# Second layer norm, queries and first context norms of a cross attention moved into its programs and the passes before it

**Trace summary.** How to read it: one execution, slowest core, us unless ns; L and a number is a source line. 1 busy time by engine, 2 the same in 40 slices (tenths; PEclk the granted TensorE clock), 3 DMA queues, 4 the chain that set the end, 5 groups by cost and what they waited for, 6 DMA issues and landing times. The chain is left out here.

```text
span 1300.3 us, 38106 instructions
## 1 busy us (share of the span) xinstructions
PE 1129.7 (87%) x15980; PEld 769.9 (59%) x15980; DVE 905.0 (70%) x1734; ACT 742.1 (57%) x1025; POOL 837.2 (64%) x1235
## 2 busy tenths in 40 slices
PE   1999558999999999999999999997576978879775
PEld 1556444666666666666666666665444747366472
DVE  6788647878787877778787877766367363765632
ACT  1344434777777777777777777776323425353341
POOL 3465488887887878787887878740058284773720
PEclk9999768999999999999999999999986988989985
DMA  7200033223232323232232323110000000000000
GB/s 172 77 1 1 2 110 117 78 97 100 82 101 86 108 66 121 74 103 94 82 115 72 107 80 107 52 49 26 18 0 2 2 8 2 1 9 1 8 2 8
DMA packets 70407, 76.01 MB, mean 58 GB/s; under 512 B 21308, under 2 KB 64956, under 8 KB 70108
## 3 DMA queue, kind: packets, MB, share of 16 engines
q1 hardware_dynamic: 70236, 73.57, 18.0%
HBM read 32.89 MB, written 0.92 MB: 26 GB/s over the span
## 5 line engine op out<-in xcount | busy, mean ns | idle before, releaser
L976 DVE TENSOR_REDUCE tops_sb<-ps_b 112x2 f32<-112x1000 f32 x384 | 460.5, 1199 | 157.6 <-PE ps_b L826 154.7
L922 ACT ACTIVATE probs_sb<-ps_a 128x896 f32<-128x896 f32 x352 | 322.6, 917 | 117.6 <-PE ps_a L807 117.6
L798 PE MATMUL ps_d<-probs_sb,values_sb 128*32 128x112 f32 x6144 | 226.8, 265 | 1.0 <-ACT probs_sb L922 1.0
L826 PE MATMUL ps_b<-keys_sb,queries_sb 64*112 64x500 f16 x768 | 164.4, 419 | 17.1 <-DVE tops_sb L976 10.6
L217 POOL TENSOR_SCALAR context_sb<-context_sb,ln_sb 125x128 f32<-125x128 f32 x384 | 167.4, 455 | 7.6 <-POOL ln_sb L235 7.5
L798 PEld LDWEIGHTS ps_d<-probs_sb,values_sb 128*32 128x32 f32 x6144 | 134.1, 109 | 40.2 <-issue 6.7
L807 PEld LDWEIGHTS ps_a<-queries_sb,keys_sb 64*128 64x128 f16 x3072 | 124.6, 102 | 49.7 <-ACT probs_sb L922 9.0
L807 PE MATMUL ps_a<-queries_sb,keys_sb 64*128 64x112 f16 x3072 | 140.2, 209 | 6.2 <-ACT probs_sb L922 6.0
L854 PE MATMUL ps_c<-xs_t_sb,w_kv_sb 128*128 128x200 f32 (+1 forms) x384 | 127.2, 430 | 0.0
L863 PE MATMUL ps_c<-w_kv_sb,xs_t_sb 128*128 128x128 f32 x768 | 120.9, 295 | 5.3 <-ACT k_rows_sb L939 5.3
L741 POOL TENSOR_TENSOR k_split_sb<-k_rows_sb,k_split_sb 128x500 f16<-128x500 f32 x96 | 109.1, 1136 | 8.0
(11 more groups left out here) (254 smaller groups left out, 1853.8 us busy)
## 6 DMA issues: line engine op xcount, KB each, us to landing
keys_sb<-k_split_sb SPq DMA_DIRECT2D x288, 125.0 KB, 2.2
context_sb<-in_ctx SPq DMA_DIRECT2D x32, 750.0 KB
queries_sb<-q_split_sb SPq DMA_DIRECT2D x24, 112.0 KB, 5.8
keys_sb<-in_ones SPq DMA_DIRECT2D x3, 375.0 KB, 5.2
w_qk_sb<-in_w_qkv SPq DMA_DIRECT2D x1, 1024.0 KB, 11.5
queries_sb<-shift_sb SPq DMA_DIRECT2D x64, 1.8 KB
x_all_sb<-in_x SPq DMA_DIRECT2D x2, 448.0 KB
queries_sb<-in_zeros SPq DMA_DIRECT2D x8, 112.0 KB, 5.6
```

The source lines that it names most:

```text
L798: last = nc.tensor.matmul(o_bank[32 * (g % 4):32 * (g % 4) + 32, 112 * (g // 4):112 * (g // 4) + 112], values[r][:, k, g, :], probs[k % 2] ...
L826: last = nc.tensor.matmul(ps_b[0:2 * T, 512 * e:512 * e + 500], queries_of(b + d, e, g), keys[(r + d) % 3][64 * e:64 * e + 64, g, 500 * u: ...
L922: nc.scalar.activation(probs[s % 2][:].rearrange("p (e n) -> p e n", e=2), halves(ps_a[:, :]), ACT.Exp).then_inc(Q["probs_ready"], 1)
L976: nc.vector.tensor_reduce(tops[(b + d) % 2][:, :, n // 3, n % 3], ps_b[0:2 * T, :].rearrange("p (e n) -> p e n", e=2)[:, :, 0:500], axis=A ...
```

**Starting point.**

| what | before |
|---|---|
| time, median of 3 runs | 1302.47 us (1302.31 to 1303.64) |
| profiled execution: time, span | 1302.12 us, 1300.3 us |
| busy: TensorE, VectorE, ScalarE, GpSimd | 1129.7, 905.0, 742.1, 837.2 us |
| granted clock, 140 to 152 us, 152 to 165, 165 to 180, 180 to 195, 195 to 216 | 0.50, 0.76, 0.71, 0.52, 0.77 |
| TensorE busy in the same stretches | 2.17, 7.85, 9.12, 10.00, 17.30 us |
| statistics of one context on VectorE (L574, L1013) | 2.42 us |
| VectorE idle before the next pass's key widening (L594) | 0.97 us |
| one quarter of the queries: L500, L503, L635, L637 | 0.6, 1.23, 0.69, 1.09 us |
| load of the queries (L761), issue to landing, median | 5.8 us |

**Reference program.**

```python
x1 = layernorm(tgt, ln1)                       # 32 x 56 x 128, fp32
result = tgt + self_attention(x1)              # causal, 16 heads of 8
xq = layernorm(result, ln2)                    # the second layer norm
xs = layernorm(src, ln2)                       # the contexts, 32 x 1500 x 128
k2, v2 = split(xs @ ed_wkv)                    # keys and values, 16 heads of 8
q2 = xq @ ed_wq                                # the queries
wei2 = softmax(q2 @ k2.T * 128 ** -0.5)
result = result + (wei2 @ v2) @ ed_wproj + ed_bproj
result = result + relu(layernorm(tgt, ln3) @ ff_w1 + ff_b1) @ ff_w2 + ff_b2
# the second layer: one token from the mean of the context, causal attention of 16 heads of 64, gated MLP
```

**Change tried.** The self attention's block ends with its last sum. In its passes VectorE takes the statistics of contexts 0 and 1 and of the first twelve row tiles, and GpSimd sums and norms contexts 0 and 1. In the cross attention's programs the first quarter of the queries is made in passes -3 and -2, and the other three in pass -1, each as a turn, a product and two split halves, through PSUM ps_d; the normed rows and the turned rows lie in the third values and keys buffers, which are therefore cleared and filled later, in pass 0. The scans of sequence 0 alternate between ps_a and ps_b. The turns of pass -2 stand at step 8, in front of its scans. The sums of a context have two places in turn.

```diff
         def context_sums(pool, b, r):
 
             link, ends = chain(pool, sum_chain, b * 3, 3)
             rows = context[r]
-            link(nc.gpsimd.tensor_tensor(sums[:], rows[:, 0:6, :], rows[:, 6:12, :], ALU.add))
+            link(nc.gpsimd.tensor_tensor(sums[:, 0:6, :], rows[:, 0:6, :], rows[:, 6:12, :], ALU.add))
             link(nc.gpsimd.tensor_tensor(sums[:, 0:3, :], sums[:, 0:3, :], sums[:, 3:6, :], ALU.add))
             link(nc.gpsimd.tensor_tensor(sums[:, 0, :], sums[:, 0, :], sums[:, 1, :], ALU.add))
-            nc.gpsimd.tensor_tensor(sums[:, 0, :], sums[:, 0, :], sums[:, 2, :], ALU.add
+            nc.gpsimd.tensor_tensor(sums[:, KT // 2 + b % 2, :], sums[:, 0, :], sums[:, 2, :], ALU.add
                                     ).then_inc(Q["sums_ready"], 1)
             ends()
 
...
                                                     w_proj0[:], start=True, stop=True)
                         last.then_inc(S["sa_done"], 1)
-                    pe.wait_ge(A["r1_ready"], 1)
-                    for q in range(NIT):
-                        pe.wait_ge(A["z2_ready"], q + 1)
-                        for u in range(U):
-                            last = nc.tensor.transpose(banks[q][:, 128 * u:128 * u + 128], z[:, U * q + u, :], ident)
-                        last.then_inc(A["z2t_done"], 1)
-                    for q in range(NIT):
-                        pe.wait_ge(A["xq_ready"], q + 1)
-                        nc.tensor.matmul(banks[4 + q], w_q[:], xn[:, q, 0, :], start=True, stop=True).then_inc(A["q2_done"], 1)
 
                 @block.scalar
...
                         if i + 1 < NIT:
                             queries_out(i + 1)
-                    for q in range(NIT):
-                        act.wait_ge(A["z2t_done"], q + 1)
-                        nc.scalar.activation(xn[:, q, 0, :], banks[q], ACT.Identity, bias=cols[:, 3:4],
-                                             scale=cols[:, 2:3]).then_inc(A["xq_ready"], 1)
-                    for q in range(NIT):
-                        act.wait_ge(A["q2_done"], q + 1)
-                        nc.scalar.mul(q_halves[:, q, 0, :], banks[4 + q], float(C) ** -0.5).then_inc(A["q_high"], 1)
-                        act.wait_ge(A["q_high"], q + 1)
-                        for h in range(2):
-                            last = nc.scalar.activation(q_split[:, 2 * U * q:2 * U * q + 2 * U, 0, T * h:T * h + T],
-                                                        q_halves[:, q, 0, :].rearrange("p (b t) -> p b t", t=TP)[:, :, 0:T],
-                                                        ACT.Identity, scale=own_in_pair[:, h:h + 1])
-                        last.then_inc(A["q_high_out"], 1)
 
                 @block.gpsimd
...
-                    pool.wait_ge(Q["st_ready"], 1)
-                    pool.wait_ge(cleared, 2)
-                    context_deviation(pool, 0)
-                    pool.wait_ge(Q["stats_ready"], 1)
-                    pool.wait_ge(Q["sums_ready"], 1)
-                    context_normed(0)
+                        if i % 2 == 0:
+                            b = i // 2
+                            pool.wait_ge(context_in[b], 16)
+                            context_sums(pool, b, b)
+                        if i == 2:
+                            pool.wait_ge(Q["st_ready"], 2)
+                            pool.wait_ge(Q["z_ready"], 3)
+                            context_deviation(pool, 1)
+                        if i == 1:
+                            pool.wait_ge(Q["st_ready"], 1)
+                            pool.wait_ge(cleared, 2)
+                            context_deviation(pool, 0)
+                        if i % 2 == 1:
+                            b = i // 2
+                            pool.wait_ge(Q["stats_ready"], b + 1)
+                            pool.wait_ge(Q["sums_ready"], b + 1)
+                            context_normed(b)
 
                 @block.vector
...
-                    for k in range(KT):
-                        ins = nc.vector.bn_stats(st[:, k, :], context[0][:, k, :])
-                    ins.then_inc(Q["st_ready"], 1)
+                    row_link = link
+
+                    def context_counted(b):
+
+                        ve.wait_ge(context_in[b], 16)
+                        if b > 0:
+                            ve.wait_ge(Q["stats_ready"], b)
+                        for k in range(KT):
+                            ins = nc.vector.bn_stats(st[:, k, :], context[b][:, k, :])
+                        ins.then_inc(Q["st_ready"], 1)
+
+                    def rows_counted(first, end):
+
+                        for n in range(first, end):
+                            ins = nc.vector.bn_stats(stats[:, n, :], r1[:, n, :])
+                        row_link(ins)
+                        for n in range(first, end):
+                            ins = nc.vector.bn_aggr(meanvar[:, n, :], stats[:, n, :])
+                        row_link(ins)
                     for i in range(NIT):
                         wait = waiter1(ve, i)
...
+                        if i < 2:
+                            context_counted(i)
+                        else:
+                            rows_counted(2 * U * (i - 2), U * i)
+                        if i == NIT - 1:
+                            n = U * i
+                            rsqrt(ve, row_link, rstd[:, 0:n], meanvar[:, 0:n, 1], newton[:, 0:n], EPS0)
                         if i == NIT - 1:
                             rows_done(i)
                         ends()
-                    ve.sem_inc(A["r1_ready"], 1)
-                    link, _ = chain(ve, ln_rows, 17, 0)
-                    layernorm(z, r1, "z2_ready")
-                    for q in range(NIT):
-                        ve.wait_ge(A["q_high"], q + 1)
-                        link(nc.vector.scalar_tensor_tensor(q_halves[:, q, 1, :], banks[4 + q], float(C) ** -0.5, q_halves[:, q, 0, :],
-                                                            ALU.mult, ALU.subtract))
-                        nc.vector.tensor_tensor(q_split[:, 2 * U * q:2 * U * q + 2 * U, 1, :].rearrange("p b (h t) -> p b h t", h=2),
-                                                q_halves[:, q, 1, :].rearrange("p (b t) -> p b t", t=TP)[:, :, 0:T].unsqueeze(2).broadcast_to([128, 2 * U, 2, T]),
-                                                own_in_pair.unsqueeze(1).unsqueeze(3).broadcast_to([128, 2 * U, 2, T]),
-                                                ALU.mult).then_inc(A["q_low_out"], 1)
-
-
-
-
-
...
+            NG = NPAIR // U
+            spare_v = values[2][:].rearrange("p k g n -> p (k g n)")
+            spare_k = keys[2][:].rearrange("p g j -> p (g j)")
+            z2 = spare_v[:, 0:NPAIR * C].rearrange("p (n c) -> p n c", c=C)
+            xq = spare_k.bitcast(F32)[:, 0:NPAIR * 128].rearrange("p (q n) -> p q n", q=NG)
+            q_halves = [half[:, 4096:6144].rearrange("p (q a n) -> p q a n", q=2, a=2)
+                        for half in (spare_v.bitcast(F16), spare_k)]
+
+            def q_half(q, part):
+
+                return q_halves[q // 2][:, q % 2, part, :]
...
+            def turns(b, s):
+
+                at = (8, 8, 8) if b == -2 else TURN
+                return [u for u in range(3) if at[u] == s]
+
+            def scan_of(b, n):
+
+                return ps_a if b == 0 and n % 2 == 1 else ps_b
...
-                        norm = has(3) and b + 3 > 0
+                        norm = has(3) and b + 3 > 1
...
+                    def fill_keys(r):
+                        sp.dma_start(keys[r][3:128:PARTS, :, 0:J], dram["ones"]).then_inc(keys_filled[r], 16)
+                    fill_keys(0)
 
                     def load_queries(n):
 
+                        sp.wait_ge(A["q_high_out"], NQ * n // (2 * U) + 1)
+                        sp.wait_ge(A["q_low_out"], NQ * n // (2 * U) + 1)
                         for part, half in ((0, 0), (1, 1), (2, 0)):
                             sp.dma_start(queries[n % 2][part:128:PARTS, :, :, :],
                                          q_split[:, NQ * n:NQ * n + NQ, half, :]).then_inc(queries_in[n % 2], 16)
-                        sp.dma_start(queries[n % 2][3:128:PARTS, :, :, :], dram["zeros"]).then_inc(queries_in[n % 2], 16)
+                        if n > 0:
+                            sp.dma_start(queries[n % 2][3:128:PARTS, :, :, :], dram["zeros"]).then_inc(queries_in[n % 2], 16)
+
+                    sp.dma_start(queries[0][3:128:PARTS, :, :, :], dram["zeros"]).then_inc(queries_in[0], 16)
...
+                        if b % NQ == 0 and b >= 0 and has(NQ):
                             load_queries(b // NQ + 1)
+                        if b == 0:
+                            sp.wait_ge(A["q_high_out"], NG)
+                            sp.wait_ge(A["q_low_out"], NG)
+                            fill_keys(2)
...
+                                if b == -2 and u == 0:
+                                    load_queries(0)
```

(157 more changed lines are left out.)

13 lines of the change are left out of this document (removed).

**Effect.** The kernel now needs 1.0% less time.

The changed kernel takes 1291.06 us in the median of four runs (1286.93 to 1291.69) against 1302.44 us before (four runs): a ratio of 0.9900, 95% interval 0.9884 to 0.9916, so 11.4 us less. A second set of four runs, beside runs of the kernel before of its own, gave a ratio of 0.9892 (0.9862 to 0.9922).

A forecast was written before the change was run, and what follows sets the result against it. It took a serial chain, with no engine full, to bound the kernel where the change acts. Terms 19 - 2 + 2 + 2 - 3.5 - 1 = 16.5 us off 1302.5 gave 1286.0 us, range 1278 to 1292.

The forecast's parts named there:

- The serial end of the self attention goes: Between last self-attention sum and cross attention: starting the cross programs right behind the self attention takes about 19 us off.
- The passes of the self attention lose about 2 us net: Self-attention passes 0 to 2 each grow about 1.4 us from counting, less 2.42 us gone before pass 0.
- From cross start to first scan, about 2 us gained: Cross attention's start: 22.9 us becomes about 20 to 21; key splits come earlier, but first queries need norm, turn, product, splits.
- From first scan to first scores, 1.5 us lost: Cross attention's first scans: two PSUM pairs save about 2 us, three turns and products on TensorE cost 3 to 4.
- The feared other case: First nine scans each stall 2 us or more on queries' waits, low clock lasts: 1306 us; slower given chance 0.03.
- The late clearing shows 1 us: Clearing the third buffers later costs VectorE about 1.8 us once, of which some 1 us shows.

**Why the prediction was right in its direction and missed one term.**

The forecast was 1286.0 us, 16.5 us less, in a range of 1278 to 1292; the kernel takes 1291.06 us, 11.4 us less. Direction and range held, the range with luck: the time lies 0.9 us under its upper end, and the profiled execution of a second set, whose median is 1290.6 us, took 1295.46 us. Term by term, from the profiled runs (spans of 1300.3 and 1289.9 us):

- **The serial end of the self attention goes: right, 19 us forecast.** The second layer norm and the queries stood alone on the chain between the last sum and the cross attention, 143.77 to 165.27 us. That gap is now 0.52 us, 21.0 us less. This is the main cause of the gain.
- **The passes of the self attention lose about 2 us net: the term that was mis-sized.** The last sum ends 11.74 us later (155.51 against 143.77). This is why the gain is smaller than forecast. The forecast let each pass grow only by the added statistics less VectorE's idle time, and it had these parts nearly right: VectorE starts its key widening (the multiplication that spreads pair 0's keys over the heads, which TensorE's scores wait for) later by 1.27, 1.28 and 1.29 us (4.2 forecast, 3.84 found), and the first scores come 1.92 us earlier, since the statistics of context 0 no longer stand in front of pass 0 (2.42 forecast). It put two others at nothing. VectorE's widenings got slower by 0.68, 4.24 and 0.65 us, 5.57 in all, because GpSimd's widenings of the other pairs, which wait for the same keys, were already running. And TensorE, kept waiting (2.56, 6.13 and 2.56 us in front of the scores, against 0.62 before), ran at half speed behind the second and the third of these waits: the eight score products of pass 2 took 1.98 us instead of 1.09, while those behind the first wait still took 1.09. The slow stretches add 4.25 us: 0.89 in those score products; 0.45 in VectorE's wait for the scores at the end of pass 2; 0.78 and 1.11 in its waits for the last exponential in passes 2 and 3; and 1.02 in pass 0, whose first score products took 1.98 and 1.99 us in the two kernels and which now starts 1.92 us earlier, so that more of it lies in the slow start (read from the rows, not tested). 3.84 + 5.57 + 4.25 - 1.92 = 11.74.
- **That cause was tested.** With GpSimd's widenings made to wait for VectorE's, and nothing else changed, the two VectorE widenings took 1.29 us in pass 2 instead of 6.38, the cross attention started 8.7 us earlier and the time was 1284.37 us (ratio to before 0.9850, against 0.9900 and 0.9892 for the change). With the statistics put into VectorE's own wait for the last exponential and the root of context 0 one pass earlier, passes 1 to 3 took 26.76, 26.77 and 27.14 us, as before the change, and the time was 1279.85 us (0.9803). With only the norm of context 0 moved away from the keys of pass 2 the widening took 2.81 us and the time was 1287.8 us (0.9862).
- **What the Trainium skill says of it.** Its page "SBUF — State Buffer", section "Who interferes with whom", says that a VectorE tensor_tensor with both inputs in SBUF contends with GpSimd's reads of SBUF, and: "Issue order, not op shape, decides who blocks." The traces agree as to the order: VectorE's two widenings took 2.14 us when it came 0.04 us first, 2.8 or 6.38 us when GpSimd did, 1.29 us when GpSimd was made to wait. By the same page of the Trainium skill, section "SBUF: two separate sides", whichever of the two starts first keeps the shared port pair for its whole instruction while the other blocks. Here one VectorE instruction lasted 5.78 us, past five further GpSimd instructions of 1.04 us each that began after it, and the measurement decides.
- **From cross start to first scan, about 2 us gained: right.** 20.31 us against 22.91, so 2.6 us (18.80 us in a second profile of the same kernel). The forecast gave the norm of context 1 in the passes as the reason, and the run with the norms put back bears it out for this stretch: it then took 29.8 us. That kernel took 1296.63 us, but since its cross attention started 7.3 us earlier it was level with the changed one at the last but one copy of finished rows, so where its longer time arises stays open.
- **From first scan to first scores, 1.5 us lost (two PSUM pairs gain 2, turns and products in the same steps cost 3.5): right as a sum.** 30.00 us against 28.48 (the forecast had read 28.3). The two parts were not run apart, so whether each was right stays open. The feared other case, in which the queries' new waits hold each of the first nine scans up by 2 us or more, did not come.
- **The late clearing shows 1 us: at most about 0.6 us.** From the first scores to the last but one copy of finished rows the changed kernel needs 2.26 us more (702.14 against 699.88). In two kernels with the same clearing (the norm of context 0 moved, and the norms put back) the first eight score products took 0.36 us, as before the change and not 0.58 as in the changed kernel, and this stretch is only 0.62 us longer. So some 0.6 us can be put down to the clearing, and 1.6 us seems to go with the low clock at that point; no run took the clearing out.
- **The rest, 2.4 us less behind that copy, is scatter.** A second profile of the same changed kernel needs 2.3 us more there than the kernel before.

**What to carry to other kernels.**

Work moved into another engine's idle time is not free because it fits there: it changes which of two engines comes first. Where both wait for the same data and slow each other, give the one on the critical path the lead, if need be by a wait for the other (here 0.9850 instead of 0.9900 of the time before). Put added work on an engine into that engine's own wait (2.4 us of statistics in waits of 1.6 to 2.5 us, with slack behind them, left the passes as long as before), not between a wait and the instruction that others wait for. And a longer wait in front of TensorE is paid twice when its clock falls (1.98 us instead of 1.09 for the products behind the 6.13 us), so size such a wait with the rows at the lower clock.

**What the runs showed of the hardware.**

- One VectorE tensor_tensor of 128x512 elements took 0.68 us alone, 1.34 to 1.53 us in passes 0, 1 and 3 of the changed kernel, where GpSimd had idled and begun its run of six such operations 0.2 to 1.2 us before VectorE's two, and 5.78 us in pass 2, where GpSimd came into that run straight from twelve operations of a norm. Why it is let in between in the one case and not in the other isn't settled by these runs.
- The meeting costs even where VectorE comes first: its two widenings took 2.14 us in the kernel before, and 1.29 us with GpSimd held back. GpSimd's six took 7.01 us in the first and 6.04 in the second.
- Small operations suffer too: the 0.17 us steps of the row root took 0.39 us, and four row norms 4.06 instead of 1.11 us, beside GpSimd's norm and sums, in the kernel with the norms put back.
- The part behind the cross attention's steady stretch took from 381.4 to 386.5 us over seven profiles with the same instructions, a spread of 5.1 us, where the whole change gains 11.4.
